# Splitting the routed weights over the first layer's steps, routing marks eight at a time, setup counts on TensorE, expert weights in halves

## What was changed

The maxima are taken in eight pieces (six tiles of hres and two of the output weights each) at the end of VectorE's steps 8 to 15; before step 16 only the scales are made. ScalarE makes the high halves of one expert at the end of each of its steps 16 to 31, VectorE the low halves at the end of its steps 18 to 33. The counts of C are added by TensorE. GpSimd clears 128 columns in place of 2048, and VectorE's first wait covers all but the last 51 constants. The small work on the similarity matrix goes between pieces of the routing. The marks are made for eight slots by one comparison each, with float16 places, and four products put the token's place in. Each expert's W1 and W2 are loaded in two halves, two blocks apart.

```diff
-        def run_steps(engine, first, last, before, behind, step, between=None, at=0):
+        def run_steps(engine, first, last, before, behind, step, phases=()):
...
+            turns = [(0, None, None)] + [((at - lo) // 2, opening, extra) for at, opening, extra in phases]
+            ends = [turn[0] for turn in turns[1:]] + [(hi - lo + 1) // 2]
...
+            for (start, opening, extra), end in zip(turns, ends):
+                if opening:
+                    opening()
                 with engine.Fori(start, end) as k:
                     for j in range(2):
                         step(k, lo + j)
+                        if extra:
+                            extra(k, lo + j)
...
+        def among(a, k, off, at, size):
+
+            pairs = a.rearrange("p (k j t) d -> p k j t d", j=2, t=size)
+            return pairs[:, bass.ds(k + off // 2 - at // 2, 1), off % 2, :, :].rearrange("p o t d -> p (o t) d")
...
         @block.sync
         def _(sp):
 
-            for s in LOOPED:
-                sp.sem_inc(s, C)
...
-            def load_weights(k, j, done, ahead=0):
+            def load_weights(k, j, done, part, ahead=0):
 
                 one = bass.ds(k, 1)
+                cut = slice(part * F0 // 2, (part + 1) * F0 // 2)
+                fs = slice(part * FB // 2, (part + 1) * FB // 2)
                 after(sp, yrow_sb, done)
-                sp.dma_start(w1_sb[:, j, :], w1_d[ahead:][one, j].rearrange("o c f -> (o c) f")).then_inc(w_in[j], 16)
-                sp.dma_start(w2_sb[:, j, :, :], w2_d[ahead:][one, j].rearrange("o p f c -> (o p) f c")).then_inc(w_in[j], 16)
...
+                sp.dma_start(w1_sb[:, j, cut], w1_d[ahead:][one, j].rearrange("o c f -> (o c) f")[:, cut]).then_inc(w_in[j], 16)
+                sp.dma_start(w2_sb[:, j, fs, :], w2_d[ahead:][one, j].rearrange("o p f c -> (o p) f c")[:, fs]).then_inc(w_in[j], 16)
+                if part == 0:
...
-                    if t == 1:
-                        load_weights(k, 1, k * BLOCKS)
-                    if t == XT + 2 and not last:
-                        load_weights(k, 0, k * BLOCKS + XT, ahead=1)
+                    if t in (1, 3):
+                        load_weights(k, 1, k * BLOCKS, t // 2)
+                    if t in (XT + 2, XT + 4) and not last:
+                        load_weights(k, 0, k * BLOCKS + XT, (t - XT) // 2 - 1, ahead=1)
...
-            make(pool.memset(zero1[:, :], 0.0))
+            make(pool.memset(zero1[:, 0:P], 0.0))
...
-            dve.wait_ge(made, MADE)
+            dve.wait_ge(made, MADE - 3 - 3 - 3 * ROUNDS)
...
-            def split_weights():
-
+            def weights_loaded():
                 dve.wait_ge(w32_in, 208)
-                dve.tensor_reduce(widest[:, 0:1], wqkv, AX.XYZ, ALU.max, apply_absolute_value=True)
-                dve.tensor_reduce(widest[:, 1:2], wo32, AX.XY, ALU.max, apply_absolute_value=True)
+
+            def take_widths(k, off):
+
+                out = tile(wide, k, off - WIDTHS_AT)
+                dve.tensor_reduce(out[:, 0:1], among(w_tiles, k, off, WIDTHS_AT, 6), AX.XY, ALU.max, apply_absolute_value=True)
+                dve.tensor_reduce(out[:, 1:2], among(wo32, k, off, WIDTHS_AT, 2), AX.XY, ALU.max, apply_absolute_value=True)
+
+            def set_scales():
+
+                dve.drain()
+                dve.tensor_reduce(widest[:, :], wide[:, 0:SPLIT_AT - WIDTHS_AT, :].rearrange("p n w -> p w n"), AX.X, ALU.max)
                 dve.drain()
...
+            def keep_low_weights(k, off):
+
+                after(dve, w16_high, number(k, off) - (SPLIT_AT + 2) + 1)
+                for w, w32, width, which in ((w16, w_tiles, 3, 0), (wo16, wo32, 1, 1)):
+                    pair = w[:, :, :, :].rearrange("p h (k j) d -> p h k j d", j=2)[:, :, bass.ds(k + off // 2 - (SPLIT_AT + 2) // 2, 1), off % 2, :]
+                    dve.scalar_tensor_tensor(pair[:, 1].rearrange("p o d -> p (o d)"),
+                                             among(w32, k, off, SPLIT_AT + 2, width).rearrange("p t d -> p (t d)"),
+                                             upscale_f[:, which:which + 1], pair[:, 0].rearrange("p o d -> p (o d)"),
+                                             ALU.mult, ALU.subtract).then_inc(w16_s, 1)
...
-            run_steps(dve, -4, T + 3, -4, 4, step, split_weights, SPLIT_AT)
+            run_steps(dve, -4, T + 3, -4, 4, step,
+                      [(WIDTHS_AT, weights_loaded, take_widths), (SPLIT_AT, set_scales, None),
+                       (SPLIT_AT + 2, None, keep_low_weights), (SPLIT_AT + 2 + E1, None, None)])
...
-            dve.wait_ge(counted, 1 + C)
-            dve.tensor_scalar(simsq[:, :], psT[:, 0:E1], 1e-12, None, ALU.add).then_inc(simprep, 1)
-            dve.wait_ge(simprep, 3)
-            dve.tensor_tensor(simn[:, :], sim_sb[:, :], simsq[:, :], ALU.mult)
...
+            dve.wait_ge(counted, 1 + C)
+            dve.tensor_scalar(simsq[:, :], psT[:, 0:E1], 1e-12, None, ALU.add).then_inc(simprep, 1)
             dve.drain()
...
             dve.memset(row_thr[:, :], -1)
+            dve.wait_ge(simprep, 3)
+            dve.tensor_tensor(simn[:, :], sim_sb[:, :], simsq[:, :], ALU.mult)
...
-            for t in range(T):
-                for slot in range(2):
-                    b = (2 * t + slot) % (2 * MARKS)
-                    if b % MARKS == 0:
-                        after(dve, marks_used, (2 * t) // MARKS - 1)
-                    dve.tensor_scalar(mark_lo[:, b, :], iota_lo[:, :], lo_f[:, t, slot:slot + 1], None, ALU.is_equal)
-                    w = dve.tensor_scalar(mark_hi[:, b, :], iota_hi[:, :], hi_f[:, t, slot:slot + 1],
-                                          place[:, t % (T // GROUPS):t % (T // GROUPS) + 1], ALU.is_equal, ALU.mult)
-                    if b % MARKS == MARKS - 1:
-                        w.then_inc(marked, 1)
+            for g in range(2 * T // MARKS):
+                b = (g % 2) * MARKS
+                t = g * MARKS // 2
+                after(dve, marks_used, g - 1)
+                dve.tensor_tensor(mark_lo[:, b:b + MARKS, :], iota_lo[:, :].unsqueeze(1).broadcast_to([P, MARKS, P]),
+                                  lo_h[:, t:t + MARKS // 2, :].rearrange("p t s -> p (t s)").unsqueeze(2).broadcast_to([P, MARKS, P]),
+                                  ALU.is_equal)
+                dve.tensor_tensor(mark_hi[:, b:b + MARKS, :], iota_hi[:, :].unsqueeze(1).broadcast_to([P, MARKS, HI]),
+                                  hi_h[:, t:t + MARKS // 2, :].rearrange("p t s -> p (t s)").unsqueeze(2).broadcast_to([P, MARKS, HI]),
+                                  ALU.is_equal)
+                dve.drain()
+                q = t % (T // GROUPS)
+                for i in range(MARKS // 2):
+                    w = dve.tensor_scalar(mark_hi[:, b + 2 * i:b + 2 * i + 2, :], mark_hi[:, b + 2 * i:b + 2 * i + 2, :],
+                                          place[:, q + i:q + i + 1], None, ALU.mult)
+                w.then_inc(marked, 1)
...
-            def split_weights():
-
+            def scales_set():
                 act.wait_ge(scale_s, 1)
...
+            def keep_high_weights(k, off):
+
+                for w, w32, width, which in ((w16, w_tiles, 3, 0), (wo16, wo32, 1, 1)):
+                    pair = w[:, 0, :, :].rearrange("p (k j) d -> p k j d", j=2)[:, bass.ds(k + off // 2 - SPLIT_AT // 2, 1), off % 2, :]
+                    high = act.activation(pair.rearrange("p o d -> p (o d)"),
+                                          among(w32, k, off, SPLIT_AT, width).rearrange("p t d -> p (t d)"),
+                                          ACT.Copy, scale=upscale_f[:, which:which + 1])
+                high.then_inc(w16_high, 1)
...
+            run_steps(act, -2, T + 2, -4, 2, step,
+                      [(SPLIT_AT, scales_set, keep_high_weights), (SPLIT_AT + E1, None, None)])
...
         @block.tensor
         def _(pe):
+
+            for s in LOOPED:
+                pe.sem_inc(s, C)
```

More of the change, by code:

```diff
@@ L50 @@
 SUM_LAG = 6
+WIDTHS_AT = 8
 SPLIT_AT = 16
@@ L206, in build @@
         lo_i = sb("lo_i", [P, 2, T, 2], U32)
-        lo_f = sb("lo_f", [P, T, 2])
         hi_f = sb("hi_f", [P, T, 2])
+        lo_h = sb("lo_h", [P, T, 2], F16)
+        hi_h = sb("hi_h", [P, T, 2], F16)
         found = sb("found", [P, GROUPS, HI])
@@ L253, in build @@
         widest = sb("widest", [P, 2])
+        wide = sb("wide", [P, T // 2, 2])
         exponent = sb("exponent", [P, 2], I32)
@@ L261, in build @@
         wqkv = hres[:, T - 3 * E1:T, :].rearrange("p (e t) d -> p e t d", t=3)
+        w_tiles = hres[:, T - 3 * E1:T, :]
         wo32 = arena[:, 0:E1 * DM].rearrange("p (e d) -> p e d", e=E1)
@@ L401, in build @@
                   pT_sb, av, o_norm, oT_p, oT_s, y_p, y_s, h_norm, h_kept, hT_p, hT_s, lg_p, lg_s, top, top_kept,
-                  searched, counted, taken, *w_in, rT_ps, rT_sb, hid_ps, hid_sb, yrow_ps,
+                  w16_high, searched, counted, taken, *w_in, rT_ps, rT_sb, hid_ps, hid_sb, yrow_ps,
```

(79 more changed lines are left out.)

## The program it belongs to

```python
x = x + tanh(g_xattn[0]) * L0_xattn(layernorm(x), ctx, ctx)   # 16 heads, full attention over 64 positions
x = x + tanh(g_ffn[0]) * L0_ffn(layernorm(x))                 # 8 experts, top 2, capacity 1280, 128 -> 512 -> 128
x = x + tanh(g_xattn[1]) * L1_xattn(layernorm(x), ctx, ctx)   # 16 heads, band of 4
x = x + tanh(g_ffn[1]) * L1_ffn(layernorm(x))                 # routed projections, see below

def L1_ffn(h, sim, gates, q_proj, k_proj, v_proj, o_proj):    # 16 experts, each 128 x 128
    rw = gating(h, sim, gates)
    q = einsum('btc,ech,bte->bth', h, q_proj, rw)             # k and v in the same way
    ao = causal_softmax(q @ k.T / sqrt(128)) @ v
    return einsum('bth,ehc,bte->btc', ao, o_proj, rw)
```

## The kernel as it stood

| What | Value |
|---|---|
| median of three runs | 1988.78 us |
| profiled execution's own time; its span | 1991.43 us; 1989.5 us |
| mean granted TensorE clock | 0.922 of full speed |
| busy: PE / DVE / ACT / POOL | 1698.6 / 1430.7 / 1167.3 / 1015.9 us |
| 169 to 420 us (first layer): PE / DVE / ACT busy | 241.76 / 206.03 / 212.78 us of 251, clock 1.00 |
| 119 to 169 us (the split): PE / DVE / ACT busy | 23.93 / 35.35 / 22.61 us of 50, clock 0.59 |
| 436 to 541 us (routing): PE / DVE busy | 8.78 / 78.68 us of 105, clock 0.50 |
| 541 to 588 us (marks): PE / DVE busy | 11.44 / 46.19 us of 47, clock 0.50 |
| 588 to 860 us (experts, start of layer 2): PE / DVE | 209.12 / 81.69 us of 272 |
| first layer, waits per step: DVE for PE psO / ACT for psR / ACT for psP | 0.44 / 0.41 / 0.42 us |

### Profiler output for the unedited kernel

One profiled execution on the slowest core, in us unless ns is written; L12 is line 12 of the kernel. 1 busy time (PEld: TensorE's weight loads), 2 busy tenths in 40 slices (PEclk: granted clock), 3 DMA queues, 4 the chain that ended last, 5 costly groups with the idle time before them and its releaser, 6 DMA issues.

```text
span 1989.5 us, 53172 instructions
## 1 busy us (share of the span) xinstructions
PE 1698.6 (85%) x15276; PEld 1303.3 (66%) x15277; DVE 1430.7 (72%) x4591; ACT 1167.3 (59%) x3374; POOL 1015.9 (51%) x1504
## 2 busy tenths in 40 slices
PE   4958999970028886699999999999999999999996
PEld 3857888860017785566767777777777777677763
DVE  3877888867881112778888888888888888888872
ACT  3866888850003332346666667666676666666754
POOL 3312333330004433526667776667776677766564
PEclk9978999985559998599999999999999999999998
DMA  4200000000005453111101111011111011110000
GB/s 147 59 16 16 22 24 22 22 22 11 24 5 83 78 79 55 34 18 23 22 17 24 24 24 24 17 22 24 24 24 22 18 23 24 24 23 17 13 5 7
DMA packets 95940, 58.82 MB, mean 30 GB/s; under 512 B 16913, under 2 KB 88977, under 8 KB 95889
## 3 DMA queue, kind: packets, MB, share of 16 engines
q1 hardware_dynamic: 88080, 44.36, 7.7%
q0 software_dynamic: 6656, 13.64, 6.7%
q10 hardware_dynamic: 1152, 0.21, 0.1%
HBM read 44.28 MB, written 13.89 MB: 29 GB/s over the span
## 4 chain that ended last, share of the span: by engine, by line
PE 73%; DVE 10%; issue 4%; ACT 4%; POOL 4%; DMA 2%; DVEq 2%; POOLq 0%; ACTq 0%; SPq 0%
PE psP L1609 22%; PE psO L1451 11%; PE psS L1683 8%; PE psR L1443 7%; PE psS L1599 5%; PE psS L1435 4%; PE psS L1571 3%; ACT pT L1240 2%; DVE arena L939 2%; DMA rows_in<-h_rows,token 2%; PE psR L1581 2%; PE psO L1581 2%; PE psS L1631 2%; POOL arena L715 2%; PE psP L1504 1%
## 5 line engine op out<-in xcount | busy, mean ns | idle before, releaser
L1609 PE MATMUL psP<-w,xsT 128*128 128x384 f16 x3072 | 543.6, 327 | 2.3 <-DVE aoT L1219 1.1
L1609 PEld LDWEIGHTS psP<-w,xsT 128*128 128x128 f16 x3072 | 299.3, 98 | 187.8 <-issue 4.0
L715 POOL TENSOR_TENSOR arena<-arena 128x512 f32<-128x512 f32 x192 | 338.0, 1761 | 35.4 <-POOL arena L715 20.8
L1343 ACT ACTIVATE arena<-psS,rwz 128x128 f32<-128x128 f32 x1024 | 279.5, 400 | 61.6 <-POOL zsum L721 49.6
L1451 PE MATMUL psO<-vx,pT 128*64 128x18 f32 x4096 | 240.3, 214 | 1.5 <-ACT pT L1240 1.5
L1451 PEld LDWEIGHTS psO<-vx,pT 128*64 128x64 f32 x4096 | 227.5, 140 | 5.3 <-issue 1.2
L1240 ACT COPY pT<-psR 128x512 f32<-128x512 f32 x256 | 151.9, 593 | 126.8 <-PE psR L1443 126.4
L661 POOL DMA_INDIRECT rows_in<-h_rows,token x80 | 75.7, 947 | 240.6 <-DVE token L1056 144.4
L1443 PE MATMUL psR<-ident,es 128*128 128x128 f32 x1024 | 170.2, 290 | 14.4 <-ACT pT L1240 14.1
L779 DVE TENSOR_REDUCE mx<-psS 128x16 f32<-128x1024 f32 x128 | 156.7, 1224 | 34.6 <-issue 15.6
L1683 PE MATMUL psS<-wo,aoT 128*128 128x512 f16 x768 | 180.4, 385 | 0.9 <-DVE aoT L1219 0.9
(11 more groups left out here) (300 smaller groups left out, 3284.9 us busy)
## 6 DMA issues: line engine op xcount, KB each, us to landing
ctok<-in_ctx_dram SPq DMA_DIRECT2D x128, 64.0 KB, 1.8
vdup<-in_ctx_dram SPq DMA_DIRECT2D x128, 64.0 KB, 3.2
expert_rows<-rows_out SPq DMA_DIRECT2D x40, 128.0 KB
h_rows<-hres SPq DMA_DIRECT2D x32, 128.0 KB, 1.8
arena<-in_L_ffn_W_dram SPq DMA_DIRECT2D x16, 256.0 KB, 4.2
out_dram<-result SPq DMA_DIRECT2D x64, 64.0 KB, 2.5
fetched<-expert_rows,fetch_row POOLq DMA_INDIRECT x128, 3.5
rows_in<-h_rows,token POOLq DMA_INDIRECT x80, 4.1
```

The lines of the kernel that those rows point to most:

```text
L715: pool.tensor_tensor(z[:, 0:4, :], z[:, 0:4, :], z[:, 4 * c:4 * c + 4, :], ALU.add).then_inc(z_half, 1)
L1343: w = act.activation(z[:, e, :], psS[:, c, (e % 4) * DM:(e % 4 + 1) * DM], ACT.Copy, scale=rwz[:, off % 2, e:e + 1])
L1609: w = pe.matmul(psP[:, 0:3 * DM], xsT[:, buffer, x_part, e, :], w16[:, w_part, e, :], start=(e == 0 and part == 0), stop=(e == E1 - 1 and ...
```

## Timing with the edit

Run time went down by 2.3%.

The changed kernel takes 1944.12 us (median of four, 1941.45 to 1945.2) against 1988.77 us of the kernel before (median of four): a ratio of 0.9773, 95% interval 0.9761 to 0.9786, 44.65 us less. The profiled executions took 1991.43 and 1943.45 us, so the two traces differ by 3 us more than the medians.

The account below looks back on a forecast made before the run. Bounds: TensorE in the first layer, its stop at step 16, VectorE alone in routing, SyncE's late first DMAs. Setup -5.5, weights net -13, routing -4.7 and -3, expert halves -3: sum -29, 1959 us, range 1944 to 1972.

Parts of the forecast that it names:

- the stop at step 16: First layer: halving the routed weights stops the pipeline from 119.23 to 169.19 us; removing this was to give back 32.7 us.
- The maxima on VectorE: First layer, eight steps: a piece costs 1.2 us, more than VectorE's spare 0.45 us; +6 us.
- The high halves: First layer, sixteen steps: about 0.8 us more on ScalarE, with waits partly needed; +9.5 us together with VectorE's low halves.
- The scales: First layer, before step 16: making the scales still costs about 4 us of the 32.7 us won.
- The setup: Kernel start: with the counts moved, SyncE starts some 5.5 us earlier, all on the path; -5.5 us.
- The routing: Routing stage: counts no longer wait for GpSimd's power and its surroundings, -4.7 us; marks eight at once, -3 us.
- The halves of the expert weights: Expert stage: loads in halves collide with row gathers twice as often and half as long; -3 us.
- The likeliest case: Whole kernel: all terms together make it 29 us less, 1959 us; faster was given 0.95.

## Review

### Why the prediction was right and wrong

**The main cause** is the stop at step 16 of the first layer that is gone. Before, VectorE's maxima, TensorE's turn, ScalarE's high halves and VectorE's low halves ran one after the other while the pipeline stood: three steps took 50.0 us in place of 17.2. Timeline of VectorE and ScalarE in the kernel before:

```profile
125.62 6.54 DVE L791 TENSOR_REDUCE widest<-hres 128x1 f32<-128x6144 f32 x1
...
143.60 1.99 ACT L1248 ACTIVATE wo<-arena,upscale_f 128x2048 f16<-128x2048 f32 x1
...
145.62 6.62 DVE L813 SCALAR_TENSOR_TENSOR w<-hres,upscale_f,w 128x6144 f16<-128x6144 f32 x1 [7.93 <-ACT wo L1248]
152.16 2.35 DVE L815 SCALAR_TENSOR_TENSOR wo<-arena,upscale_f,wo 128x2048 f16<-128x2048 f32 x1
```

The halving itself held the chain from 125.6 to 154.5 us, and TensorE's granted clock was 0.50 of full speed (its lower level, 1.2 GHz) from 129 to 167 us, so that the steps behind it ran slowly too (32 value products took 3.13 us at 160.10 us, and 1.76 us at 169.19 us). With this part alone changed the kernel took 1973.2 us against 1989.98, and routing began 19.8 us earlier.

**What came back of that was mis-sized.** Of the 32.7 us that the stop cost, the prediction gave back 19.5 to the spread-out work; in the changed trace it is 12.6. The value product that began at 426.79 us begins at 401.22, 25.6 us earlier, 5.5 of which the setup brought (44.82 to 39.34 us at the first shown), so the split's net is 20.1 us and not 13.
- The maxima on VectorE: 0.94 and 0.41 us for the two reductions of a piece, and the step grew from 5.75 to 6.33 us, 4.6 us in eight steps where 6 were put down.
- The high halves: the step grew to 5.99 us, 4 us in sixteen steps where 9.5 were put down for both halves. This is the largest miss within the split. ScalarE's two pieces were listed with 0.62 and 0.40 us and took about 0.8 us together, as estimated, but the prediction let only part of ScalarE's waits absorb them. Waits of ScalarE over 97 us, in the kernel before (169 to 266 us) and in the changed one (133 to 230 us):

```profile
ACT qx L1299 <- PE psP L1504: 7.7, 17, 1.0
ACT pT L1240 <- PE psR L1443: 7.0, 17, 0.5
```

```profile
ACT qx L1336 <- PE psP L1545: 6.2, 17, 0.4
```

  The wait of 7.0 us for the turned probabilities is no longer listed. ScalarE became the engine that sets the step, TensorE waits for it (8.3 us in 16 times where it was 3.5 in 17), and VectorE's low halves (0.61 and 0.35 us) hid beside it: the two loads fell into the same steps, so their prices do not add.
- The scales: about 4 us, as put down; this is what is left of the 12.6 us.

**The setup** was sized right up to the second layer: 5.5 us forecast, and at that layer's first reciprocal the trace is 6.0 us ahead with the setup alone changed and 5.1 us later with the old setup put back into the changed kernel. That VectorE's start waits for the small loads was half of it. Before, the last load was issued at 11.73 us and took 3.8 us to land, and VectorE began at 15.88 us, right behind the last of GpSimd's constants (8.88 us and 6.97 us long); the change brings both forward. After it the last load, 7.0 us earlier, takes 5.4 us to land, and VectorE gains 5.7 us. What the moved counts give without the shorter wait for constants was not measured.

The setup was wrong in being added as a plain shift. Alone it made the kernel 10.4 us slower (2000.41 us beside 1989.98). With the old setup put back into the changed kernel about 8 us were lost: it is 36.4 us faster than the kernel before (1954.31 us beside 1990.69), the whole change 44.65 us; the four runs with the old setup lie 8.9 us apart. The difference lies in the second layer's steps. Alone, VectorE's sum over the fetched rows fell beside a GpSimd addition in every fourth step and took 1.84 for 0.34 us; in the whole change the same sum takes 0.34 us in nearly every step. Over all traces such a sum took 0.93 to 1.91 us beside such an addition and at most 0.41 us elsewhere. The one execution traced with the setup alone is 4.8 us longer than that of before, so the rest of the 10.4 us is not seen. With the sum moved out of the addition's way the collisions went, but all steps grew, and the time stayed at 1996.36 us, so no run shows the price of the collisions by itself. That the whole change kept what the setup gives was luck: nothing in the prediction weighed the second layer's rhythm.

The Trainium skill says in "GPSIMD Engine Reference", section "8. Key points", that GpSimd shares its SBUF interfaces with VectorE and contends with VectorE instructions that have two SBUF inputs. The trace agrees: the sum has two, and it takes 1.84 us when the addition starts in it.

**The routing** was right in mechanism and size: 4.7 us forecast for the small work moved between pieces of the routing and 3 us for the marks made eight at a time, and 8.9 us less with this part alone (1981.09 us), 4.6 and 3.9 us of it in the two places by its trace. The marks' wide comparison of 1,024 float16 elements took 1.22 us, the same as 1,024 float32 elements in the subtraction of the maxima, so a group of eight cost almost what it did.

The Trainium skill, "VectorE: DVE Perf Modes", section "What auto-detection actually checks", has VectorE take the mode of twice the rate that a two-input operation can reach if every tensor is 16-bit with step ±1. The broadcast places have step 0, and the trace agrees with 1.22 us.

**The halves of the expert weights** were under-sized, -3 forecast, -8.9 in the changed trace and -7.6 us with this part alone (1982.37 us). The prediction counted twice as many collisions of half the length. The largest gaps between blocks, 11.3, 8.7, 11.4 and 13.6 us where 3.6 to 3.9 is usual, shrank with the halves alone to 8.9, 5.5, 8.7 and 12.1 us, while of the second halves only one shows as a gap (5.6 us). The gaps are longer than TensorE's waits for gathers, which fell by 3.5 us only (24.7 to 21.2 us). Another 4.1 us lie in TensorE's own work. Busy time, count and clock of the stage in the kernel before and then with the halves alone:

```profile
588.00:777.00 189.00, 161.01 (x1040) 147.15 (x1040) 32.85 (x84) 67.79 (x164) 75.72 (x80) 0.93 0.52 74
```

```profile
588.00:769.00 181.00, 156.94 (x1040) 143.73 (x1040) 33.08 (x85) 67.69 (x164) 75.67 (x80) 0.95 0.61 79
```

The first pair is the window and its length, the second TensorE's busy time and its 1,040 products, and 0.93 or 0.95 the granted clock. In the kernel before, TensorE waited 2.60, 3.17, 2.7 and 5.2 us for gathers in the four gaps, and with each wait the granted clock fell: it was 0.57, 0.50, 0.51 and 0.50 on the mean of 646 to 650, 677 to 680, 694 to 697 and 739 to 741 us. With the halves alone the waits there and in the new gap were 1.4 to 1.9 us, and the clock behind them stayed at 1.00; only with the last, of 3.4 us, it fell to 0.50 (732 to 735 us). The first of these places, in the kernel before and then with the halves alone:

```profile
645.32 0.44 PE L1560 MATMUL psT<-ident,rows_in 128*128 128x128 f32 x2 [2.60 <-DMA rows_in<-h_rows,token]
645.59 2.95 PE L1571 MATMUL psS<-rowsT,arena 128*128 128x256 f32 x8
```

```profile
644.84 0.44 PE L1564 MATMUL psT<-ident,rows_in 128*128 128x128 f32 x2 [1.89 <-DMA rows_in<-h_rows,token]
645.11 1.89 PE L1575 MATMUL psS<-rowsT,arena 128*128 128x256 f32 x8
```

So the step that failed is the price of 3 us, taken from the number and the length of the collisions alone: the slower products behind a wait were put at nothing, and they are about half of the gain. Why the halved loads leave shorter waits is argued only. A reading that fits: rows are fetched two blocks ahead, and a delay is lost only so far as it exceeds that lead. How large the lead is was not measured by itself.

The Trainium skill, "DMA: Bandwidth & Descriptors", section "Issuing engines are not separate DMA queues", has DMAs from SyncE and GpSimd run on the same 16 DMA engines and interleave. The trace agrees: in the kernel before a gather issued at 667.6 us, with loads under way from 667.3 to 673.9 us, took 8.8 us to land, where the median is 4.1 us.

**The second layer** was not in the sum at all: a term put at nothing. It gave 5.5 us between the traces, of which the medians hold less, since the profiled execution of the kernel before was 2.7 us over its median. Most of it is in the first three steps, which take 18.6, 18.7 and 19.5 us before and 16.9, 17.3 and 17.7 after. Two things are behind them.
- In the trace of before TensorE's granted clock is 0.72 on the mean of 880 to 884 us, between its two levels of 1.2 and 2.4 GHz, after a wait of 1.79 us for VectorE; in the changed kernel the same place (839 to 843 us), behind a wait of 1.78 us, keeps 1.00. In all five kernels with the old setup the clock falls in the first step of that layer (0.91 on its mean), and the step takes 18.4 to 18.8 us; in all three with the new setup it stays at 1.00, and the step takes 16.9 or 17.0 us.
- In the second and third step of the kernel before VectorE's sum fell beside a GpSimd addition as above and took 1.91 and 1.05 us; in the changed kernel none of the first three steps has this. Between the two the granted clock fell once more, to 0.57 on the mean of 909 to 913 us.

Why the setup decides whether the clock falls there stays open, and so does why alone it led to the pattern of four steps.

**At the end of the first layer** 1.4 us were lost: the last value products took 3.21 us for 1.85, at a granted clock of 0.60 between 404 and 408 us.

The likeliest case was thus forecast with the right sign and the right main term, and 15.7 us short by the medians (44.65 measured, 29 forecast). By the traces, which differ by 47.8 us, the terms that failed are three: what the spread-out work costs back (7 us too much), the loads in halves (6 us too little) and the second layer with its start, put at nothing (6.8 us); 1.4 us were lost at the end of the first layer.

### What to carry to other kernels

Work that stops a whole pipeline is cheap when it is spread over the pipeline's steps, and its price is not its length but what is left after each engine's own waits are used up; engines loaded in the same steps paid the larger price here, not the sum. Loads that disturb a prefetch can gain by being cut, even where their number doubles: the gaps that they leave are what to count, with the slower products behind a long one. A shift of some microseconds ahead of a loop whose engines get in each other's way is not a constant: it can change the loop's rhythm by more than the shift, so parts that are timed alone need not add up (here -16.8, -8.9, -7.6 and +10.4 us, together -22.9, for a change of -44.65). It is the setup that does not add: the other three make -33.3 together, and the change without the setup measured -36.4.

### What was not expected of the hardware

- A VectorE sum of 128x128 float32 took 1.84 us in place of 0.34 us with a GpSimd addition of 128x512 beginning 0.42 us after it. With the setup alone changed it recurred every four steps for most of the second layer, which took 1107.9 us for 1097.4.
- In the expert stage eight products took 2.95 us behind a wait of 2.60 us and 1.89 us behind one of 1.89 us, with the granted clock at 0.57 and at 1.00.
- With 0.8 us more work in a step that ScalarE filled for 4.9 of 5.7 us, the step grew by 0.25 us only.
- Float16 made no difference to a comparison with a broadcast operand: 1.22 us for 1,024 elements.
- With SyncE's semaphore counts taken away its first DMA issued at 0.80 us in place of 6.23 us.
